# A vision tower on one core: embedding in transposed fp32, paired projections, row-tiled scores and statistics per half

## The diff under test

The embedding is made transposed and in plain fp32, half of the tokens at a time (392 columns): the first 128 channels with the patch weights as the stationary side, the last 64 as two quarters in the two column halves of the array. The bias is added on ScalarE and VectorE as the result is copied out, so the split into high and low parts, the transpositions of h0 and the row form of h0 are gone. Two tiles (one of each quarter) are projected together: the last 64 rows in the two row halves, then the first 128 rows per tile, in fp32. The prior mean comes in as a 99th row of u. q and k are laid out with 32 rows per head, so that four heads share the array's rows in the scores and no spread q is made; all four banks of scores are masked in two instructions, and the bank pair also takes the transposed q and k. The statistics of s, the norms, gates and coefficients are made for each half of the tiles, interleaved with the projections of the second half and the first tiles of attention. The residual is added by two matmuls with the identity into the bank of the output projection; ScalarE normalises from there. Transpositions of h1 and logits are spread over the loop. Four matmuls on zeros start the program. The rest, from the top-k on, is as before but for two bank numbers.

```diff
+            for n in range(WARM):
+                pe.matmul(bank[2][0:TT, 0:HALF], warm[:, 0:TT], warm[:, :], start=True, stop=True)
+            def embed_a(h):
...
+                    last = pe.matmul(bank[0][:, 0:HALF], wp_sb[:, c, 0:KA], x_sb[:, h, c, :],
+                                     start=(c == 0), stop=(c == KX - 1))
+            def embed_b(h):
...
+                for c in range(KX):
+                    for q in range(2):
+                        last = pe.matmul(bank[1][q * KB:(q + 1) * KB, 0:QUART], wp_sb[:, c, KA:D],
+                                         x_sb[:, h, c, q * QUART:(q + 1) * QUART], start=(c == 0), stop=(c == KX - 1))
-                    parts = [(x_hi0, wp_hi), (x_lo0, wp_hi), (x_hi0, wp_lo)]
...
+            def project_low(p):
+                g, c0 = p // 2, p % 2 * TT
+                pe.wait_ge(h0B_ready, g + 1)
...
+                    pe.wait_ge(qk_read, 2 * p)
+                    pe.wait_ge(vug_ready, 2 * p)
+                for b, w0, n in parts:
+                    for q in range(2):
+                        rows = slice(q * KB, (q + 1) * KB)
+                        pe.matmul(bank[4 + 2 * q + b][0:TT, 0:n], h0TB[rows, g, c0:c0 + TT],
+                                  wproj_sb[rows, 1, w0:w0 + n], start=True, stop=False)
+            def project(n):
...
+                    pe.matmul(bank[4 + 2 * q + b][0:TT, 0:cs], h0TA[:, of_tile(j)], wproj_sb[:, 0, w0:w0 + cs],
+                              start=False, stop=True).then_inc((qk_psum, vug_psum)[b], 1)
...
+            def turn_qk(i):
...
+                    pe.wait_ge(p_ready, 2 * i)
+                pe.wait_ge(qk_ready, SEQ.index(i) + 1)
+                for c in range(2 * HG):
+                    last = pe.transpose(bank[c // HG][:, c % HG * TT:(c % HG + 1) * TT], qk[:, i, c * 128:(c + 1) * 128],
                                         ident[0:TT, 0:TT])
...
+                for g in range(HG):
+                    for r in range(HR):
+                        rows = slice(r * HP, (r + 1) * HP)
+                        last = pe.matmul(bank[r][0:TT, g * TT:(g + 1) * TT], qkT[rows, i % 2, 1, g * TT:(g + 1) * TT],
+                                         qkT[rows, i % 2, 0, g * TT:(g + 1) * TT], start=True, stop=True)
...
+                pe.matmul(r_bank(j)[0:TT, 0:KA], h0TA[:, of_tile(j)], ident, start=False, stop=False)
+                pe.matmul(r_bank(j)[0:TT, D - 128:D], h0TB[:, j // NH, c0:c0 + TT],
+                          cst[:, (C_SLO, C_SHI)[q]:(C_SLO, C_SHI)[q] + 128], start=False, stop=True).then_inc(wo_done, 1)
...
+            embed_a(0)
+            embed_b(0)
+            pe.wait_ge(proj_in, 32)
+            project_low(0)
+            project(0)
+            project(1)
+            embed_a(1)
+            pe.wait_ge(consts_in, 48)
+            sum_u(0)
+            project_low(1)
+            project(2)
+            project(3)
+            embed_b(1)
+            sum_u(1)
+            project_low(2)
+            project(4)
+            project(5)
+            turn_s(0)
             turn_qk(0)
...
+            sum_u(2)
+            project_low(3)
+            project(6)
+            turn_es(0)
+            project(7)
+            sum_es(0)
+            scores(0)
+            sum_u(3)
             turn_qk(1)
...
             for i in range(1, NT):
+                scores(i)
+                attend(i - 1)
+                if i == 1:
+                    turn_s(1)
+                if i == 2:
+                    turn_es(1)
+                if i == 3:
+                    sum_es(1)
+                if i + 1 < NT:
+                    turn_qk(i + 1)
                 if i >= 2:
...
+                    turn_o(i - 2)
                 if i >= 3:
...
+                    project_o(i - 3)
                 if i >= 4:
...
+                    turn_h1(i - 4)
+                if i >= 5:
+                    logits(i - 5)
...
+            embedded_b(0)
+            rope(0)
+            rope(1)
+            sum_squares(0)
+            dot_u(0)
+            rope(2)
+            rope(3)
+            embedded_b(1)
+            sum_squares(1)
+            dot_u(1)
+            dve.wait_ge(es_zero, 1)
+            scale_s(0)
+            rope(4)
+            sigmoid_gates(0)
+            rope(5)
+            shift_s(0)
+            invert_norm(0)
+            sum_squares(2)
+            dot_u(2)
+            copy_es(0)
+            rope(6)
+            rope(7)
+            copy_cum(0)
+            coefficients(0)
```

More of the change, by code:

```diff
@@ L23 @@
 KX = PIX // 128
+KP = KX // 2
 DK = D // 2
@@ L47 @@
 SMALL = 4
+HP = 32
+HG, HR = 3, 4
+NH = NT // 2
+SEQ = (0, 2, 1, 3, 4, 6, 5, 7)
+WARM = 4
 C_ID, C_TRI, C_REV = 0, 128, 128 + TT
-C_COS = C_REV + CAP
+C_SLO = C_REV + CAP
+C_SHI = C_SLO + 128
+C_COS = C_SHI + 128
 C_SIN = C_COS + DH
-C_HM = C_SIN + DH
-C_T = C_HM + G6
+C_T = C_SIN + DH
 C_RT = C_T + 1
-C_N = C_RT + 1
-P_B, P_TAU, P_N = 0, D, D + H
+C_NRT = C_RT + 1
+C_EPS = C_NRT + 1
+C_N = C_EPS + 1
+P_BA, P_BB, P_TAU, P_N = 0, 1, 2, 2 + H
 QK, VU = 2 * D, 2 * D + 2 * H
@@ L83, in build @@
         wsd_sb = sb("wsd_sb", [128, FSK, D])
+        rank_in = sb("rank_in", [64, 3, HALF])
         attention = ctx.enter_context(ExitStack())
@@ L191, in build @@
[L191 to L196, removed]
@@ L312, in turn_h0 @@
[L312 to L325, removed]
-                for b, c0, n, done in ((3, 0, QK, qk_psum), (4, QK, VU, vug_psum)):
-                    b += 3 * (j % 2)
-                    parts = ((h0T_hi, 0, wproj_hi), (h0T_lo, 0, wproj_hi), (h0T_hi, TT, wproj_b),
-                             (h0T_lo, TT, wproj_b), (h0T_hi, 0, wproj_lo))
-                    for m, (x, x0, w) in enumerate(parts):
-                        last = pe.matmul(bank[b][0:TT, 0:n], x[:, j % 2, x0:x0 + TT], w[:, c0:c0 + n],
-                                         start=(m == 0), stop=(m == len(parts) - 1))
-                    last.then_inc(done, 1)
@@ new lines, in embed_b @@
+            def embed_b(h):
+                if h:
+                    pe.wait_ge(h0B_ready, h)
+                for c in range(KX):
+                    for q in range(2):
+                        last = pe.matmul(bank[1][q * KB:(q + 1) * KB, 0:QUART], wp_sb[:, c, KA:D],
+                                         x_sb[:, h, c, q * QUART:(q + 1) * QUART], start=(c == 0), stop=(c == KX - 1))
+                        if c == KX - 1:
+                            last.then_inc(emb_b_done, 1)
+            parts = ((0, 0, QK), (1, QK, VU))
@@ new lines, in project, with sum_u @@
+            def project(n):
+                j, q = SEQ[n], n % 2
+                if q == 0:
+                    pe.wait_ge(h0A_ready, n // 4 + 1)
+                for b, w0, cs in parts:
+                    pe.matmul(bank[4 + 2 * q + b][0:TT, 0:cs], h0TA[:, of_tile(j)], wproj_sb[:, 0, w0:w0 + cs],
+                              start=False, stop=True).then_inc((qk_psum, vug_psum)[b], 1)
+            def sum_u(p):
+                pe.wait_ge(vug_ready, 2 * p + 2)
+                if p == 0:
+                    pe.wait_ge(mu_in_row, 16)
+                else:
+                    pe.wait_ge(u_read, p)
+                for q in range(2):
+                    last = pe.matmul(bank[3 if p < 3 else 7][0:TT, q * D:(q + 1) * D], tri_mu,
+                                     vug[:, SEQ[2 * p + q], D:2 * D], start=True, stop=True)
+                last.then_inc(usum_done, 1)
@@ L373, in turn_qk, with scores @@
                 last.then_inc(qkT_psum, 1)
[L375 to L391 removed]
+            def scores(i):
+                pe.wait_ge(qkT_ready, i + 1)
+                if i == 0:
+                    pe.wait_ge(cum_read, 1)
+                    pe.wait_ge(u_read, 3)
+                if i >= 3:
+                    pe.wait_ge(oT_ready, i - 2)
+                if i >= 5:
+                    pe.wait_ge(h1T_ready, i - 4)
+                for g in range(HG):
[3 more added lines that the diff above has]
+                                         qkT[rows, i % 2, 0, g * TT:(g + 1) * TT], start=True, stop=True)
+                        if g == HG - 1:
+                            last.then_inc(score_done, 1)
@@ L410, in turn_o @@
+                last.then_inc(att_psum, 1)
             def turn_o(j):
                 pe.wait_ge(on_ready, j + 1)
+                pe.wait_ge(p_ready, 2 * min(j + 3, NT))
                 if j >= 1:
@@ L491, in _ @@
-            scores(1)
-            turn_qk(2)
+            embed_a(0)
[16 more added lines that the diff above has]
+            turn_s(0)
@@ L525, in _ @@
+            project_o(NT - 3)
+            turn_h1(NT - 4)
+            logits(NT - 5)
+            pe.wait_ge(ws_in, 32)
+            pe.wait_ge(h1T_ready, NT // 2)
+            shared_part(0, 0)
+            project_o(NT - 2)
             turn_h1(NT - 3)
             logits(NT - 4)
-            pe.wait_ge(ws_in, 32)
-            shared_part(0, 0, 0)
+            pe.wait_ge(mix_ready, NT)
+            shared_part(0, 1)
```

(176 more changed lines are left out.)

772 lines of the change are left out of this document (261 added, 511 removed).

## The computation

```python
h = patches @ W.T + b                          # (16, 49, 768) -> 192
q, k, v, u = (h @ Wx.T for each)               # 12 heads of 16
gate = h @ Wg.T                                # two used per head
bar_u = (tau * mu + cumsum(u)) / (tau + t)
s = -sum(u * bar_u) / sqrt(16)
q, k = l2norm(rope(q)), l2norm(rope(k))
e = exp(s - max over the tokens of s)
kv = k outer v
M = alpha * cumsum(e * kv) + beta * cumsum(s * kv) + gamma * cumsum(kv)
#   alpha, beta, gamma from sigmoids of gate, cumsum(e), cumsum(s), t
h = layernorm(h + headnorm(q @ M) @ Wo.T)
# every expert takes its 98 best tokens by sigmoid(h @ gate_weight.T)
h = layernorm(h + sum of score * expert(h[ids]) + shared(h))
```

## Where the time went without the edit

| | before |
|---|---|
| median of 3 runs | 266.12 us (261.25 to 267.41) |
| profiled execution, its own time | 263.3 us |
| its span in the profile | 261.5 us |
| PE busy | 225.1 us (86%) |
| PEld busy | 195.0 us (75%) |
| DVE busy | 145.6 us (56%) |
| POOL busy | 102.7 us (39%) |
| ACT busy | 72.6 us (28%) |
| mean granted TensorE clock | 0.953 |
| the chain that ended last | PE 51%, DVE 30%, DMA 7%, issue 4%, POOL 4% |

### Profiler output for the unedited kernel

How to read it: one execution, slowest core, us unless ns; L and a number is a source line. 1 busy time by engine, 2 the same in 40 slices (tenths; PEclk the granted TensorE clock), 3 DMA queues, 4 the chain that set the end, 5 groups by cost and what they waited for, 6 DMA issues and landing times.

```text
span 261.5 us, 4653 instructions
## 1 busy us (share of the span) xinstructions
PE 225.1 (86%) x1760; PEld 195.0 (75%) x1760; DVE 145.6 (56%) x408; ACT 72.6 (28%) x188; POOL 102.7 (39%) x106
## 2 busy tenths in 40 slices
PE   2669999589899987999869999999999999999800
PEld 2559898347688876657558899999999999999700
DVE  1886999999999989699960222222222222222153
ACT  3354644341321224343334211111111111112002
POOL 0465543363799751033118233332523435322200
PEclk9998999959999999999989999999999999999965
DMA  7818999100000001210002368898989898321212
GB/s 240 261 46 248 424 424 422 51 0 0 3 1 4 15 18 31 59 53 0 0 0 61 103 220 287 300 309 302 294 302 302 281 311 293 98 24 14 32 72 92
DMA packets 10501, 39.19 MB, mean 150 GB/s; under 512 B 2493, under 2 KB 5854, under 8 KB 8432
## 3 DMA queue, kind: packets, MB, share of 16 engines
q1 hardware_dynamic: 7390, 35.59, 37.9%
q0 software_dynamic: 2688, 2.74, 6.0%
q10 hardware_dynamic: 402, 0.57, 0.7%
HBM read 35.76 MB, written 3.14 MB: 149 GB/s over the span
## 4 chain that ended last, share of the span: by engine, by line
PE 51%; DVE 30%; DMA 7%; issue 4%; POOL 4%; ACT 2%; SPq 1%; ACTq 0%; POOLq 0%; DVEq 0%
PE bank L579 16%; PE bank L589 10%; PE bank L571 9%; DMA x_sb<-x 3%; PE bank L404 3%; DVE top_val L1159 3%; PE bank L388 3%; DVE top_idx L1154 3%; DMA y_rows<-o_exp,row_i 3%; DVE rank_in L1164 3%; PE bank L477 2%; DVE pT L1015 2%; PE bank L331 2%; DMA y<-y_rows 2%; DVE q_exp L240 1%
## 5 line engine op out<-in xcount | busy, mean ns | idle before, releaser
L1193 DVE TENSOR_TENSOR hidT<-silu_g,bank 128x294 f32<-128x294 f32 x32 | 14.7, 461 | 68.6 <-ACT silu_g L788 68.6
L579 PE MATMUL bank<-xT,w_sb 128*128 128x98 f32 x384 | 46.7, 278 | 0.0
L894 POOL DMA_INDIRECT y_rows<-o_exp,row_i x15 | 23.1, 1540 | 58.2 <-DMA y_rows<-o_exp,row_i 42.6
L579 PEld LDWEIGHTS bank<-xT,w_sb 128*128 128x128 f32 x384 | 44.1, 192 | 1.5
L788 ACT ACTIVATE silu_g<-bank 128x294 f32<-128x294 f32 x32 | 13.3, 417 | 82.6 <-PE bank L579 82.6
L589 PE MATMUL bank<-w_sb,hidT 128*98 128x192 f32 x192 | 33.7, 326 | 0.0
L589 PEld LDWEIGHTS bank<-w_sb,hidT 128*98 128x98 f32 x192 | 30.1, 165 | 0.0
L571 PEld LDWEIGHTS bank<-xT,w_sb 64*128 64x128 f32 x384 | 22.7, 187 | 4.5 <-issue 4.5
L571 PE MATMUL bank<-xT,w_sb 64*128 64x98 f32 x384 | 25.3, 278 | 0.6 <-issue 0.6
L878 POOL DMA_INDIRECT xg<-h_rows,row_i x16 | 16.0, 1001 | 16.7 <-DVE row_i L1184 8.4
L404 PEld LDWEIGHTS bank<-v,pT 98*98 98x98 f32 x192 | 17.7, 167 | 4.0 <-issue 2.8
(11 more groups left out here) (181 smaller groups left out, 391.3 us busy)
## 6 DMA issues: line engine op xcount, KB each, us to landing
w_sb<-w_exp SPq DMA_DIRECT2D x16, 1728.0 KB, 9.0
x_sb<-x SPq DMA_DIRECT2D x7, 294.0 KB, 3.4
h_rows<-h SPq DMA_DIRECT2D x8, 73.5 KB
y_rows<-y_base SPq DMA_DIRECT2D x1, 588.0 KB
y<-y_rows SPq DMA_DIRECT2D x1, 588.0 KB, 4.4
wp_sb<-w_patch SPq DMA_DIRECT2D x2, 288.0 KB, 4.7
wsgu_sb<-ws_gu SPq DMA_DIRECT2D x1, 576.0 KB, 5.5
wproj_sb<-w_proj SPq DMA_DIRECT2D x1, 396.0 KB, 6.4
```

The costliest lines, as they stand in the source:

```text
L579: last = pe.matmul(bank[2 * h + part][:, i * CAP:(i + 1) * CAP], w_sb[:, e % WRING, WG + part * F + f0:WG + part * F + f0 + 128], xT[:, e ...
L894: pool.indirect_dma_start(y_dram, bass.IndirectOffsetOnAxis(ap=row_i[:, e:e + 1], axis=0), o_exp[:, e % 2, :], None, compute_op=ALU.add).t ...
L1193: dve.tensor_tensor(hidT[:, e % 2, h, :], silu_g[:, h, :], bank[2 * h + 1][:, 0:FH * CAP], ALU.mult)\
```

## Measured

The edit cost 1.5% of the run time.

The changed kernel takes 265.74 us, the median of 10 runs (264.45 to 267.01); the kernel before, run beside it, 262.52 us. The ratio is 1.0147, 95% interval 1.0107 to 1.0187: slower by 1.5%, clear of noise though under 2%, where 249 us were forecast. The runs of one kernel spread by 1 to 3%, for the most part with the mean clock that TensorE was granted, and a ratio compares the faster runs of each kernel alone, so it is not the quotient of the two medians.

The account below looks back on a forecast made before the run. Up to the logits the old kernel was a chain with VectorE nearly full; logits at 95 to 96 us instead of 111, some 16 us less and nothing behind giving it back, made 249 us, between 240 and 257.

Parts of the forecast that it names:

- Projection stage: Ahead of attention: embedding 8 plus 4 to 8 us, projections 10.6 plus 5.3, sums of u 2.6; scores start about 47.
- First mix at 50: Between projections and attention: half the tiles' statistics run beneath the projections, first mix at about 50 us instead of 66.7.
- The loop: Attention loop: TensorE 5 us a tile against a pitch of 4.8 now, VectorE about 4, no gain; last mix near 85.
- The end of the loop: Drain after the last mix: 10 us against 11 now, logits ready at 95 to 96 us instead of 111.
- The strongest way to the other side: Shared banks a serial chain of 7 us a tile, projections stretched to 60 us: about 272 us; slower, chance 0.03.

## Afterwards

### Why the prediction was wrong

I forecast 249 us, because the logits would be ready at 95 to 96 us instead of 110.8. They were ready at 112.7, and the kernel took 265.74 us against 262.52 (ratio 1.0147).

**The main cause.** The stages ahead of the first mix became 11.3 us shorter, but the seven tiles of attention after it took 44.1 us where they had taken 33.6 and were forecast at 35, and the end of the loop 13.2 where it had taken 10.5. The largest part of that which the runs put a number on is TensorE's clock: it was granted at 0.50 from 45 to 75.5 us, after TensorE had been busy for only 2.5 of the 5 us before, and attend took 4.24 us a tile instead of 2.25. With matmuls that nobody reads in TensorE's waits the clock stayed at 1.00 there, the profiled span fell from 262.8 to 256.3 us, and the ratio to the kernel before from 1.0147 to 0.9941. So holding the clock alone turned 1.5% slower into 0.6% faster. Of the 17 us by which the logits came later than forecast it is 6.5 us; the rest lies ahead of the first mix, in the loop and at its end. The Trainium skill's page "TensorE: Matmul & The Clock Gate" (Part 1) says that "the default state is throttled, and activity releases the throttle"; the trace agrees, with 0.50 after the waits and 1.00 again at 60 us instead of 75.5 once the short waits of the loop were filled.

**Projection stage: the sums held, the start did not.** I put the embedding at 12 to 16 us, the projections at 16, all of it from 11 us on, and the first scores at 47. The embedding took 13.0 us, the projections 18.0, 2 us more than forecast; but the embedding started at 6.7 us already and TensorE waited 2.3 us instead of 4, so the first scores ran at 42.3. That the first scores came 4.7 us early is luck, as far as the forecast goes.

**First mix at 50: too early.** I let the coefficients of the first half run beneath the projections. But the nine instructions that make them stood ahead of the first mask in VectorE's program, from 42.35 to 46.3 us, though its scores were done at 43.1; with six of the nine left out the first mix came at 52.1 instead of 55.4. With the clock held instead it came at 52.2, so 3.2 us of the delay are the low clock.

**The loop: the step that failed.** I added TensorE's work to 5 us a tile at full clock, set 4 for VectorE beside it, and took the larger sum for the pitch, 35 us for seven tiles. Three things in it were wrong. The first is the clock, which I put at full without a reason: held there, the seven tiles took 40.8 us instead of 44.1. The second is the order of VectorE's program, which I put at nothing: the mask of a tile stood behind the head normalisation of the tile two before it, and that normalisation goes through five changes of engine. With the mask moved ahead, and the clock held, the seven tiles took 38.2 us, although VectorE had been busy for only 39 of 60 us. The third is the 5 us: a late tile holds 5.6 us of TensorE's work at full clock, more even than the 5.2 of the kernel before. Scores took 0.78 us where I had 0.5, attend 2.25 where I had 2.08, and turning q and k 0.69 where it had been 0.34. With the mask moved the late tiles came every 5.78 us, TensorE busy for 5.61 of them. What remains between 38.2 and 35 was not taken apart by a run; the trace has it in these late tiles and in one of 7.0 us, in which VectorE makes the second half's coefficients ahead of a mask.

**The causes hide each other.** Each remedy alone gave little: the clock back 15 us earlier 2.9 us at the logits and 1.2 us of span, the statistics of the second half left out without the clock 0.9 us at the logits and 0.5 us of span (262.8 to 262.3), within the noise. At 1.2 GHz TensorE's own 6.7 us and its wait for the copy of q and k filled a tile of 7.5 us, so that VectorE's order did not show; at 2.4 GHz VectorE's order showed, and behind it TensorE's 5.6 us.

**The end of the loop: mis-sized.** I put it at 10 us; it took 13.2, and 13.2 with the clock held too. Three pieces of the shared expert, 1.34 us each, stand in TensorE's queue between the last projections and logits, and all three lie on the chain that ended last; before, one of 0.85 did. No run took them out, so that they are the reason is not shown.

**The strongest way to the other side** was named in part: I gave 272 us for a serial chain of 7 us a tile over the shared banks together with projections stretched to 60 us. The tiles took 6.3 us on the average, but three of the seven at the low clock, which I had not named, and the projections ended at 41 us.

### What to carry to other kernels

When TensorE gets through early and then waits in pieces for another engine, as here, look at the granted clock of the next stretch before adding up its columns. For the pitch of a loop over several engines, add up the busiest engine with every piece that joins it (a layout that makes one step shorter can make another longer, as the turn of q and k here), and then follow one tile around the loop, counting what stands ahead of each instruction in its engine's program. When one remedy gives little, hold the other limit away and try again, as here with the clock filled by unread matmuls.

### What the runs showed of the hardware that was not expected

- The clock fell without any long wait: with six of the nine instructions for the coefficients left out, TensorE waited 1.42, 1.25 and 0.83 us between 40.7 and 46.5; the clock was 0.50 from about 46 on, and back only at about 70.
- Once low, it stayed low in the changed kernel with TensorE 25.5 of 30.5 us busy by the records, over a wait of 0.7 to 0.8 us in each tile; with those waits filled it came back at 60 instead of 75.5 us.
- Four heads in four groups of 32 rows did not make the scores four times as fast. The Trainium skill's page "TensorEngine Tiling (Array Packing)" (Theoretical Speedup) gives a factor of up to 4 for 32 rows; here 1.98 us became 0.78, a factor of 2.5.
